# Two stacked graph attention layers: loads, tile writes and one PSUM bank reordered at the start and the end of the kernel

## Chip, cores and metric

The kernel runs on one NeuronCore of a Trainium2 chip. The metric is device time in microseconds from start to end of one execution. A program of TensorE (matmul), VectorE (DVE), ScalarE (ACT), GpSimd (POOL) and SyncE (SP, which only issues transfers) is written out by hand, with semaphores between the engines.

## What is computed

x is 32 graphs of 256 nodes with 256 features, float32; adj is 32 masks of 256 by 256, int32. Two layers of the same form follow each other, each with its own weights:

```
Q, K, V = x @ Wq, x @ Wk, x @ Wv
sc  = where(adj == 0, -inf, Q @ K.T / sqrt(256));  w = softmax(sc)
y   = x + (w @ V) @ Wo + bo
x   = (y - mean(y)) * rsqrt(var(y) + 1e-5) * gamma + beta
```

## The kernel before

**Folded weights and split numbers.** The kernel folds Wk and Wq into one matrix A and Wv and Wo into one matrix C for each layer (combine_weights, L488). Scores are then x A^T x^T and the values x C. Each float32 operand of a large matmul is split into a rounded high half (ScalarE, a copy to fp32r) and a low half (VectorE or GpSimd, the difference), and a product is three matmuls: low by high, high by low, high by high.

**Items and slots.** An item is one graph in one layer. item_order lists 64 items: the first eight graphs of layer 0, graphs 0 and 1 of layer 1, then in turn two graphs of layer 0 and two of layer 1, and six graphs of layer 1 at the end. Each engine runs a loop over 64 slots, slot(k), in which it works on several items at different stages, always in the same order. In slot k TensorE turns prob of item k-2 (turn, L591) where that isn't left to VectorE, projects h for a later item (project or project_pair, L512 to L529), makes the scores and values of item k (L574) and the weighted average of item k-2 (L617). Items 10 to 61 (PAIRED) are projected two at a time: item n's even slot makes one half of h for both, the odd slot the other half (project_pair with r = 0 or 1). All of these go through the bank ps_h; ps_pt takes the turned prob. For even items from 8 to 56 (BY_BLOCKS) prob isn't turned on TensorE: VectorE transposes 32 by 32 blocks (blocks_of_prob, L960), SyncE writes them to DRAM and reads them back turned (L417 to L422 and L434 to L439), ScalarE and GpSimd split them.

**Between the layers.** Layer 0's result of a graph is x_mid. The steps after the average of item j are: the residual sum on VectorE (slot j+3), the normalisation on ScalarE, the beta add on GpSimd (add_beta, slot j+4, beta_slot), which gives x_mid, VectorE's block transpose (blocks_of_mid, block_slot: j+5, but j+4 for items 54 and 55, which are "prompt"), SyncE's write to DRAM and its four reads back into xt_mid (L412 to L433), ScalarE's high half xt_hi (high_half_of_x, L691) and GpSimd's low half xt_lo (L1032). The program's names in the trace follow the buffers: x_mid lives in the buffers of the weights, so `w_WqT<-normal,beta` is a beta add and `blocks<-w_WqT` its block transpose.

**What sets the order.** Nothing is planned at run time: the order is that of the functions slot(k) of the five engines. SyncE issues all transfers on one queue and waits in order, so a wait for one tile holds back every transfer that stands behind it. The start has a list of loads by hand (L379 to L400); the later loads of xt, x and adj stand in SyncE's slot(k) and wait until their buffer is free (L404 to L411). x_first (L162) says whether the halves of a later item's x are made first or last in a slot on ScalarE and GpSimd.

Of the kernel before, what the change touches and what calls it, by code (L numbers as in the profile page):

```python
# [62 lines left out]
def gnn_two_layers(nc, x, x_t, adj, weights, out):  # L63
# [12 lines left out]
    BEFORE_LAST_X = (POS[0, B - 2], POS[0, B - 1])  # L76
    BY_BLOCKS = [k for k in range(8, 58) if k % 2 == 0]
# [53 lines left out]
    def block_slot(j):  # L131

        return beta_slot(j) if prompt(j) else beta_slot(j) + 1
# [28 lines left out]
    def x_first(n, k):  # L162

        return ORDER[n][0] == 0 or 14 <= n < 60 or n == PAIRED.stop
# [20 lines left out]
    with ExitStack() as ctx:  # L185
# [144 lines left out]
        def h_bank(k):  # L330

            if k == 0:
                return ps_sv[1][:, :, 0, :]
            return ps_xt[:] if k == 1 else ps_h[:]
# [23 lines left out]
        def _(sp):  # L358
# [19 lines left out]

            load_weight(0, "WqT", qk_loaded)  # L379
# [14 lines left out]
            load_adj(2)  # L394
            load_weight(1, "WvT", vo_loaded)
            load_weight(1, "Wo", vo_loaded)
            load_x(2)
            load_adj(3)
# [3 lines left out]
            def slot(k):  # L402
                it, old = item(k), item(k - 2)
                if it.layer == 0 and ORDER[k][1] + 4 < B:  # L404
                    wait_items(sp, xt_lo_done, it)
                    load(xt_in[it.b4], xt_rows[it.b + 4], xt_loaded[it.b4])
# [47 lines left out]
        def _(pe):  # L454
# [64 lines left out]
            def project_pair(it, r):  # L519

                wait_items(pe, xt_lo_done, it, lag=r - 1)
                wait_items(pe, h_lo_done, it, lag=1)
                rows, first = slice(r * P, (r + 1) * P), it.n8 - r
                terms = [(a, xt, f) for f in range(DC)
                         for a, xt in ((a_lo, xt_hi_all), (a_hi, xt_lo_all), (a_hi, xt_hi_all))]
                for i, (a, xt, f) in enumerate(terms):
                    last = nc.tensor.matmul(ps_h[:], a[it.layer][:, f, rows], xt[:, first:first + 2, f, :],  # L527
                                            start=(i == 0), stop=(i == len(terms) - 1))
                last.then_inc(h_psum, 1)  # L529
# [44 lines left out]
            def scores_and_values(it, k):  # L574

                if k == 4:
                    pe.wait_ge(w_lo_done, C_READY[1])
                wait_items(pe, h_lo_done, it, lag=1 - h_ready(k))
                wait_items(pe, v_lo_done, it, lag=2)
                xh, xl, hh, hl = xt_hi[it.n8], xt_lo[it.n8], hc_hi_all, hc_lo_all  # L580
                for c in range(LC):
                    rows = slice(c * P, (c + 1) * P)
                    terms = [(u, w, f) for f in range(DC) for u, w in ((xl, hh), (xh, hl), (xh, hh))]
                    for i, (u, w, f) in enumerate(terms):
                        last = nc.tensor.matmul(ps_sv[it.n2][:, c, :, :], u[:, f, rows], h_and_c(w, k, f),  # L585
                                                start=(i == 0), stop=(i == len(terms) - 1))
                    last.then_inc(sv_psum[c], 1)
                    if k == PAIRED.start - 1 and c == 0:
                        project_pair(item(PAIRED.start + 1), 1)

            def turn(it):  # L591

                wait_items(pe, prob_done, it)
                if it.n == EXTRA:
                    wait_items(pe, h_lo_done, item(PAIRED.stop - 1))
                elif it.n > 0:
                    pe.wait_ge(pt_lo_done, TURNS[it.n] - 1)
                transpose4(pt_bank(it), prob[it.n2]).then_inc(pt_psum, 1)
# [34 lines left out]
            def slot(k):  # L633
# [10 lines left out]
                if k == 3:  # L644
                    combine_weights(1, 1)
                if k > 0:
                    scores_and_values(it, k)
                else:
                    first_values()
                for old in turned(k):  # L650
# [19 lines left out]
        def _(act):  # L670
# [31 lines left out]
            def high_half_of_h(it, k):  # L702
                if k in PAIRED:
                    high_half(it, h_psum, hc_hi[h_set(k)][:, it.n2, 0:2, :], ps_h[:], h_hi_done)
                else:
                    high_half(it, h_psum, h_half(hc_hi_all, k), h_bank(k)[:], h_hi_done)
# [41 lines left out]
            def slot(k):  # L748
# [24 lines left out]
                if k == 3:  # L773
                    split_c(1)
                for c in range(LC):
# [9 lines left out]
                    if k == PAIRED.start - 1 and c == 0:  # L785
                        high_half_of_h(item(PAIRED.start + 1), PAIRED.start + 1)
                last.then_inc(v_hi_done, 1)
                if k == LAST:
# [21 lines left out]
        def _(dve):  # L810
# [26 lines left out]
            def low_half_of_h(it, k):  # L837
                if k in PAIRED:
                    low_half(it, h_hi_done, hc_lo[h_set(k)][:, it.n2, 0:2, :], ps_h[:],
# [80 lines left out]
            def slot(k):  # L920
# [8 lines left out]
                for mid in mid_blocks(k):  # L929
                    blocks_of_mid(mid)  # L930
# [8 lines left out]
                if k == PAIRED.start - 1:  # L939
                    low_half_of_h(item(PAIRED.start + 1), PAIRED.start + 1)  # L940
# [9 lines left out]
                if k == 3:  # L950
                    split_c(1)
                if by_blocks(it):
                    blocks_of_prob(it)
                low_half(it, v_hi_done, v_lo[it.n3][:], ps_sv[it.n2][:, :, 1, :], v_hi[it.n3][:], v_lo_done)

# [60 lines left out]
        def _(pool):  # L1016
# [69 lines left out]
            def slot(k):  # L1086
# [9 lines left out]
                for old in at(beta_slot, k):  # L1096
                    if prompt(old.n):
                        add_beta(old)
                bias_of_x(it, k)
                for old in at(beta_slot, k):  # L1100
                    if not prompt(old.n):
# [47 lines left out]
```

## Time and profile before

| | us |
|---|---|
| median of 3 runs | 409.04 (408.83 to 409.29) |
| the profiled execution | 409.53 |
| its span, first to last instruction | 407.7 |
| busy: TensorE, VectorE, GpSimd, ScalarE | 389.1, 343.9, 321.3, 318.2 |
| mean granted clock of TensorE | 0.992 of full |

The profile is one execution of the program. Busy time of TensorE counts matmuls as modelled; they overlap, so a busy TensorE is not one at its peak. In the timeline an instruction's row gives its start, its duration, engine, line, the tile written and those read, and in brackets the idle time of the engine before it with the instruction that ended that time. PE is TensorE, DVE VectorE, ACT ScalarE, POOL GpSimd, and SPq is SyncE's queue of transfers.

### The profile page before, as it was taken

Reading aid. Unit: us, or ns where it says so; the run is one execution under the profiler, and the core shown is the slowest. Engines: PE = TensorE matmul, PEld = TensorE weight load, DVE = VectorE, ACT = ScalarE, POOL = GpSimd, SP = SyncE. Lnnn points to the kernel's source line nnn. Section 1 sums busy time; section 2 is a strip of 40 time slices with the busy share of each in tenths; the row PEclk is TensorE's granted clock in tenths of the full one; section 3 lists DMA queues with packets and bytes.
Section 4 is the critical chain, followed back from the end, with each engine's and each line's share of the span. In section 5 each row is a group of like instructions: output and inputs, shape, how many; then the busy total and the mean of one; then the engine's idle time right before and its main releaser. Section 6 shows DMA issues by size and latency. Waiting matters only on the chain. (4 is left out here: it accounts for less than half of the span.)

```text
span 407.7 us, 8347 instructions
## 1 busy us (share of the span) xinstructions
PE 389.1 (95%) x2206; PEld 339.8 (83%) x2206; DVE 343.9 (84%) x1229; ACT 318.2 (78%) x963; POOL 321.3 (79%) x286
## 2 busy tenths in 40 slices
PE   7989998899999999999999999999999999979992
PEld 7978997687888888888888888888888888868891
DVE  1548999798898979999898988899898998859897
ACT  3457768769988887879888897889888887858783
POOL 0636677788989888998989898998989898666682
PEclk9999999999999999999999999999999999989998
DMA  8983146455555646565656555566555352422122
GB/s 244 330 257 126 41 149 208 153 155 189 187 190 179 207 137 199 168 187 192 186 177 207 187 185 149 176 194 198 179 183 182 105 165 74 136 80 91 51 80 78
DMA packets 78975, 66.88 MB, mean 164 GB/s; under 512 B 6864, under 2 KB 71632, under 8 KB 78928
## 3 DMA queue, kind: packets, MB, share of 16 engines
q1 hardware_dynamic: 78928, 66.35, 51.6%
q8 instruction: 18, 0.29, 0.4%
q14 instruction: 29, 0.24, 0.2%
HBM read 42.99 MB, written 23.33 MB: 163 GB/s over the span
## 5 line engine op out<-in xcount | busy, mean ns | idle before, releaser
L777 ACT ACTIVATE prob<-ps_sv,neg_max 128x256 f32<-128x256 f32 x128 | 60.7, 474 | 53.7 <-DVE neg_max L886 53.6
L585 PE MATMUL ps_sv<-hc_hi,xt_lo 128*128 128x512 f32 x252 | 99.2, 394 | 0.0
L585 PE MATMUL ps_sv<-hc_lo,xt_hi 128*128 128x512 f32 x252 | 98.3, 390 | 0.0
L585 PE MATMUL ps_sv<-hc_hi,xt_hi 128*128 128x512 f32 x252 | 98.2, 390 | 0.0
L886 DVE CUSTOM_DVE_ANT_0 ps_sv<-ps_sv,mask 128x256 f32<-128x256 f32 x128 | 54.4, 426 | 17.2 <-PE ps_sv L585 17.0
L1039 POOL TENSOR_TENSOR xt_lo<-xt_in,xt_hi 128x512 fp32r<-128x512 f32 x31 | 40.4, 1303 | 32.1 <-ACT xt_hi L700 31.9
L738 ACT ACTIVATE normal<-centred,rstd 128x256 f32<-128x256 f32 x124 | 56.4, 509 | 5.6 <-POOL rstd L1083 5.6
L1036 POOL TENSOR_TENSOR xt_lo<-xt_mid,xt_hi 128x512 fp32r<-128x512 f32 x32 | 41.9, 1310 | 20.8 <-ACT xt_hi L696 20.8
L585 PEld LDWEIGHTS ps_sv<-hc_hi,xt_hi 128*128 128x128 f32 x252 | 47.4, 188 | 10.1
L585 PEld LDWEIGHTS ps_sv<-hc_hi,xt_lo 128*128 128x128 f32 x252 | 47.5, 189 | 9.8
L835 DVE TENSOR_TENSOR v_lo<-ps_sv,v_hi 128x512 fp32r<-128x512 f32 x64 | 43.2, 675 | 14.7 <-ACT v_hi L784 14.7
L585 PEld LDWEIGHTS ps_sv<-hc_lo,xt_hi 128*128 128x128 f32 x252 | 47.5, 189 | 9.7
L1083 POOL TENSOR_TENSOR rstd<-var_eps,minus_half 128x2 f32<-128x2 f32 x64 | 45.6, 714 | 6.7 <-DVE var_eps L852 6.7
L784 ACT ACTIVATE v_hi<-ps_sv 128x256 fp32r<-128x256 f32 x128 | 48.5, 379 | 0.0
L527 PE MATMUL ps_h<-xt_hi,a_lo 128*128 128x512 f32 x104 | 43.9, 422 | 4.6 <-POOL xt_lo L1036 2.4
L835 DVE TENSOR_TENSOR hc_lo<-ps_h,hc_hi 128x512 fp32r<-128x512 f32 x62 | 41.9, 675 | 6.7 <-ACT hc_hi L689 5.6
L1077 POOL TENSOR_TENSOR x_bias<-x_in,bo 128x512 f32<-128x512 f32 x32 | 42.0, 1314 | 5.4 <-DVE ps_xt L900 2.7
L1066 POOL TENSOR_TENSOR x_out<-normal,beta 128x512 f32<-128x512 f32 x30 | 38.8, 1296 | 3.5 <-ACT normal L738 3.5
L527 PE MATMUL ps_h<-xt_lo,a_hi 128*128 128x512 f32 x104 | 41.5, 399 | 0.0
L527 PE MATMUL ps_h<-xt_hi,a_hi 128*128 128x512 f32 x104 | 41.3, 397 | 0.0
L475 PE MATMUL ps_o<-v_hi,pt_lo 128*128 128x256 f32 x128 | 36.8, 287 | 2.2 <-DVE pt_lo L835 1.2
L689 ACT ACTIVATE hc_hi<-ps_h 128x512 fp32r<-128x512 f32 x62 | 36.8, 593 | 2.5 <-PE ps_h L475 1.5
(157 smaller groups left out, 1127.4 us busy)
## 6 DMA issues: line engine op xcount, KB each, us to landing
xt_in<-in_x_t_dram SPq DMA_DIRECT2D x32, 256.0 KB, 3.2
adj_in<-in_adj_dram SPq DMA_DIRECT2D x32, 256.0 KB, 4.1
x_in<-in_x_dram SPq DMA_DIRECT2D x32, 256.0 KB, 3.9
bounce<-blocks SPq DMA_DIRECT2D x32, 256.0 KB, 3.1
xt_mid<-bounce SPq DMA_DIRECT2D x128, 64.0 KB, 2.1
out_dram<-x_out SPq DMA_DIRECT2D x30, 256.0 KB, 2.4
p_bounce<-p_blocks SPq DMA_DIRECT2D x25, 256.0 KB, 2.1
w_WvT<-p_bounce SPq DMA_DIRECT2D x52, 64.0 KB, 2.0
```

Source lines behind the costliest of these rows:

```text
L527: last = nc.tensor.matmul(ps_h[:], a[it.layer][:, f, rows], xt[:, first:first + 2, f, :], start=(i == 0), stop=(i == len(terms) - 1))
L585: last = nc.tensor.matmul(ps_sv[it.n2][:, c, :, :], u[:, f, rows], h_and_c(w, k, f), start=(i == 0), stop=(i == len(terms) - 1))
L738: last = nc.scalar.activation(normal[it.n2][:, c, :], centred[it.n2][:, c, :], ACT.Identity, scale=rstd[it.n2][:, c:c + 1])
L777: last = nc.scalar.activation(prob[it.n2][:, c, :], ps_sv[it.n2][:, c, 0, :], ACT.Exp, scale=-1.0, bias=neg_max[it.n2][:, c:c + 1], accum_ ...
L784: last = nc.scalar.activation(v_hi[it.n3][:, c, :], ps_sv[it.n2][:, c, 1, :], ACT.Copy)
L835: nc.vector.tensor_tensor(dst, src, hi.bitcast(F32), ALU.subtract).then_inc(done, 1)
L886: nc.vector.tensor_tensor_reduce(out=ps_sv[it.n2][:, c, 0, :], in0=ps_sv[it.n2][:, c, 0, :], in1=mask[it.mask][:, c, :], scale=1.0, scalar ...
L1036: nc.gpsimd.tensor_tensor(by_block(xt_lo[it.n8]), of_blocks(xt_mid[it.b2]), by_block(xt_hi[it.n8]).bitcast(F32), ALU.subtract).then_inc(xt ...
L1039: nc.gpsimd.tensor_tensor(xt_lo[it.n8][:], xt_in[it.b4][:], xt_hi[it.n8][:].bitcast(F32), ALU.subtract).then_inc(xt_lo_done, 1)
L1066: nc.gpsimd.tensor_tensor(x_out[it.b2][:], normal[it.n2][:], per_row(beta[1]), ALU.add).then_inc(out_done, 1)
L1077: nc.gpsimd.tensor_tensor(x_bias[it.n3][:], src[:], per_row(bo[it.layer]), ALU.add).then_inc(x_bias_done, 1)
L1083: nc.gpsimd.tensor_tensor(rstd[it.n2][:], var_eps[it.n2][:], minus_half[:], ALU.pow).then_inc(rstd_done, 1)
```

## The change

At the start: xt (x transposed) of graphs 4 and 5 is loaded from within the list of loads rather than from slots 0 and 1, and adj of graph 3 before x of graph 2. The combination of layer 1's Wv and Wo on TensorE and its split on ScalarE and VectorE move from ahead of slot 3's scores and probabilities to behind them. For items 0 to 3, 50 and 51 (QUICK), GpSimd's beta add stands ahead of the bias add of the slot, VectorE's block transpose moves from the head of the next slot to near the end of the same slot, and SyncE's write and, where it follows directly, its reads move with it. For item 11 (BESIDE) the second half of the pair's h is projected into ps_pt behind slot 9's scores, not into ps_h between their halves, with its splits moved behind the values' on ScalarE and VectorE; turn of item 9 now waits for that low half. The halves of x of items 60, 61 and 63 are made first in their slots.

```diff
+    QUICK = (0, 1, 2, 3, POS[0, B - 4], POS[0, B - 3])
+    BESIDE = PAIRED.start + 1
@@ def block_slot(j):
-        return beta_slot(j) if prompt(j) else beta_slot(j) + 1
+        return beta_slot(j) if prompt(j) or j in QUICK else beta_slot(j) + 1
@@ def x_first(n, k):
-        return ORDER[n][0] == 0 or 14 <= n < 60 or n == PAIRED.stop
+        return ORDER[n][0] == 0 or n >= 14
@@ def h_bank(k):
+            if k == BESIDE:
+                return ps_pt[:]
             return ps_xt[:] if k == 1 else ps_h[:]
@@ sync
+            def load_next_xt(it):
+                wait_items(sp, xt_lo_done, it)
+                load(xt_in[it.b4], xt_rows[it.b + 4], xt_loaded[it.b4])
...
             load_adj(2)
+            load_next_xt(item(0))
             load_weight(1, "WvT", vo_loaded)
             load_weight(1, "Wo", vo_loaded)
+            load_adj(3)
             load_x(2)
-            load_adj(3)
+            load_next_xt(item(1))
             load_x(3)
             load_vectors(1)
             def slot(k):
...
-                if it.layer == 0 and ORDER[k][1] + 4 < B:
-                    wait_items(sp, xt_lo_done, it)
-                    load(xt_in[it.b4], xt_rows[it.b + 4], xt_loaded[it.b4])
+                if k > 1 and it.layer == 0 and ORDER[k][1] + 4 < B:
+                    load_next_xt(it)
@@ tensor: project_pair
-                wait_items(pe, h_lo_done, it, lag=1)
+                if it.n == BESIDE:
+                    pe.wait_ge(pt_lo_done, TURNS[BESIDE - 4])
+                else:
+                    wait_items(pe, h_lo_done, it, lag=2 if it.n == BESIDE + 1 else 1)
...
-                    last = nc.tensor.matmul(ps_h[:], ...
+                    last = nc.tensor.matmul(h_bank(it.n), ...
@@ tensor: scores_and_values
-                    if k == PAIRED.start - 1 and c == 0:
-                        project_pair(item(PAIRED.start + 1), 1)
@@ tensor: turn
+                    if it.n == BESIDE - 2:
+                        wait_items(pe, h_lo_done, item(BESIDE))
@@ tensor: slot
-                if k == 3:
-                    combine_weights(1, 1)
                 if k > 0:
                     scores_and_values(it, k)
                 else:
                     first_values()
+                if k == 3:
+                    combine_weights(1, 1)
+                if k == PAIRED.start - 1:
+                    project_pair(item(BESIDE), 1)
@@ scalar: slot (and vector: slot in the same way with low_half_of_h)
-                if k == 3:
-                    split_c(1)
                 for c in range(LC):
...
-                    if k == PAIRED.start - 1 and c == 0:
-                        high_half_of_h(item(PAIRED.start + 1), PAIRED.start + 1)
                 last.then_inc(v_hi_done, 1)
+                if k == 3:
+                    split_c(1)
+                if k == PAIRED.start - 1:
+                    high_half_of_h(item(BESIDE), BESIDE)
@@ vector: slot
                 for mid in mid_blocks(k):
-                    blocks_of_mid(mid)
+                    if mid.n not in QUICK:
+                        blocks_of_mid(mid)
...
+                for mid in mid_blocks(k):
+                    if mid.n in QUICK:
+                        blocks_of_mid(mid)
                 if by_blocks(it):
                     blocks_of_prob(it)
                 low_half(it, v_hi_done, v_lo[it.n3][:], ...
@@ gpsimd: slot
                 for old in at(beta_slot, k):
-                    if prompt(old.n):
+                    if prompt(old.n) or old.n in QUICK:
                         add_beta(old)
                 bias_of_x(it, k)
                 for old in at(beta_slot, k):
-                    if not prompt(old.n):
+                    if not prompt(old.n) and old.n not in QUICK:
                         add_beta(old)
```

## Rows read from the trace of the kernel before

**Rows 1.** The page: span, and busy time of each engine.
```profile
span 407.7 us, 8347 instructions
PE 389.1 (95%) x2206; PEld 339.8 (83%) x2206; DVE 343.9 (84%) x1229; ACT 318.2 (78%) x963; POOL 321.3 (79%) x286
```
**Rows 2.** Timeline of TensorE: matmuls with idle time ahead of them.
```profile
27.45 0.39 PE L475 MATMUL ps_o<-v_hi,pt_lo 128*128 128x256 f32 x1 [1.19 <-DVE pt_lo L835]
31.28 0.45 PE L499 MATMUL ps_sv<-w_Wo,w_WvT 128*128 128x256 f32 x1 [0.27 <-DVE v_lo L835]
...
63.14 0.39 PE L475 MATMUL ps_h<-xt_hi,a_lo 128*128 128x256 f32 x1 [1.05 <-POOL xt_lo L1036]
73.83 0.47 PE L527 MATMUL ps_h<-xt_hi,a_lo 128*128 128x512 f32 x1 [1.63 <-DVE hc_lo L835]
90.36 0.47 PE L527 MATMUL ps_h<-xt_hi,a_lo 128*128 128x512 f32 x1 [0.57 <-DVE hc_lo L835]
95.44 0.39 PE L475 MATMUL ps_o<-v_hi,pt_lo 128*128 128x256 f32 x1 [0.73 <-POOL pt_lo L1045]
...
360.31 0.80 PE L527 MATMUL ps_h<-xt_hi,a_lo 128*128 128x512 f32 x1 [2.44 <-POOL xt_lo L1036]
386.88 0.39 PE L475 MATMUL ps_h<-xt_hi,a_lo 128*128 128x256 f32 x1 [0.64 <-POOL xt_lo L1036]
```
**Rows 3.** Windows: stretch, length, busy time by engine, granted clock, DMA share, GB/s.
```profile
120.00:300.00 180.00, 179.86 (x999) 156.63 (x998) 160.43 (x591) 153.36 (x467) 161.50 (x141) 1.00 0.58 181
...
357.00:363.00 6.00, 3.56 (x14) 2.84 (x13) 3.17 (x16) 3.51 (x10) 3.37 (x4) 0.77 0.35 107
```
**Rows 4.** Timeline of TensorE around slots 58 and 59.
```profile
365.89 0.39 PE L585 MATMUL ps_sv<-hc_hi,xt_hi 128*128 128x512 f32 x1
366.11 0.28 PE L475 MATMUL ps_o<-v_hi,pt_lo 128*128 128x256 f32 x1
...
367.90 0.48 PE L527 MATMUL ps_h<-xt_hi,a_lo 128*128 128x512 f32 x1
...
372.10 0.28 PE L475 MATMUL ps_xt<-v_hi,pt_lo 128*128 128x256 f32 x1
```
**Rows 5.** Timeline at the start: two issues on SyncE's queue, then ScalarE.
```profile
10.46 0.47 SPq L360 DMA_DIRECT2D adj_in<-in_adj_dram  x1
...
17.56 1.75 SPq L360 DMA_DIRECT2D xt_in<-in_x_t_dram  x3
...
25.55 0.63 ACT L700 ACTIVATE xt_hi<-xt_in 128x512 fp32r<-128x512 f32 x1 [2.50 <-DMA xt_in<-in_x_t_dram]
```
**Rows 6.** Timeline of slots 7 to 9: GpSimd, VectorE and ScalarE.
```profile
59.82 1.29 POOL L1061 TENSOR_TENSOR w_Wo<-normal,beta 128x512 f32<-128x512 f32 x1
59.88 1.52 DVE L979 TENSOR_SCALAR mask<-adj_in 128x512 bf16<-128x512 int32 x1
61.11 0.63 ACT L696 ACTIVATE xt_hi<-xt_mid 128x512 fp32r<-128x512 f32 x1 [1.38 <-DMA xt_mid<-bounce]
...
74.19 2.55 POOL L1036 TENSOR_TENSOR xt_lo<-xt_mid,xt_hi 128x512 fp32r<-128x512 f32 x2
```
**Rows 7.** Timeline of slots 56 to 59: SyncE's queue, ScalarE, GpSimd, VectorE.
```profile
353.80 0.34 SPq L422 DMA_DIRECT2D p_bounce<-p_blocks  x1
...
354.71 1.93 SPq L432 DMA_DIRECT2D xt_mid<-bounce  x4
...
358.29 0.63 ACT L696 ACTIVATE xt_hi<-xt_mid 128x512 fp32r<-128x512 f32 x1 [1.72 <-DMA xt_mid<-bounce]
...
362.45 1.27 POOL L1045 TENSOR_TENSOR pt_lo<-w_WvT,pt_hi 128x512 fp32r<-128x512 f32 x1 [1.54 <-ACT pt_hi L713]
...
365.00 0.71 DVE L958 STREAM_TRANSPOSE blocks<-w_WqT 128x512 f32<-128x512 f32 x1 [2.72 <-POOL w_WqT L1061]
365.64 0.65 DVE L835 TENSOR_TENSOR hc_lo<-ps_h,hc_hi 128x512 fp32r<-128x512 f32 x1
...
370.12 0.67 DVE L835 TENSOR_TENSOR pt_lo<-ps_pt,pt_hi 128x512 fp32r<-128x512 f32 x1
```

More of the change, by code:

```diff
@@ L526, in project_pair @@
                 for i, (a, xt, f) in enumerate(terms):
-                    last = nc.tensor.matmul(ps_h[:], a[it.layer][:, f, rows], xt[:, first:first + 2, f, :],
+                    last = nc.tensor.matmul(h_bank(it.n), a[it.layer][:, f, rows], xt[:, first:first + 2, f, :],
                                             start=(i == 0), stop=(i == len(terms) - 1))
@@ L703, in high_half_of_h @@
                 if k in PAIRED:
-                    high_half(it, h_psum, hc_hi[h_set(k)][:, it.n2, 0:2, :], ps_h[:], h_hi_done)
+                    high_half(it, h_psum, hc_hi[h_set(k)][:, it.n2, 0:2, :], h_bank(k), h_hi_done)
                 else:
@@ L838, in low_half_of_h @@
                 if k in PAIRED:
-                    low_half(it, h_hi_done, hc_lo[h_set(k)][:, it.n2, 0:2, :], ps_h[:],
+                    low_half(it, h_hi_done, hc_lo[h_set(k)][:, it.n2, 0:2, :], h_bank(k),
                              hc_hi[h_set(k)][:, it.n2, 0:2, :], h_lo_done)
@@ L938, in slot @@
                 mask_scores(it, 0)
-                if k == PAIRED.start - 1:
-                    low_half_of_h(item(PAIRED.start + 1), PAIRED.start + 1)
                 for old in summed(k):
@@ L949, in slot @@
                     split_a()
-                if k == 3:
-                    split_c(1)
+                for mid in mid_blocks(k):
+                    if mid.n in QUICK:
+                        blocks_of_mid(mid)
                 if by_blocks(it):
@@ L954, in slot @@
                 low_half(it, v_hi_done, v_lo[it.n3][:], ps_sv[it.n2][:, :, 1, :], v_hi[it.n3][:], v_lo_done)
+                if k == 3:
+                    split_c(1)
+                if k == PAIRED.start - 1:
+                    low_half_of_h(item(BESIDE), BESIDE)
             def turn_blocks(dst, src):
```

## The prediction

> **What bounds the kernel now.** I began with the page's span and busy times [rows 1]: TensorE is busy for 389.1 of 407.7 us. So 18.6 us of it are idle, and the question is where. The second view is TensorE's timeline, of which I kept each instruction that stood still for more than 0.1 us [rows 2]. Leaving out the first 8 us and all after the last matmul, there are ten stalls; the group shows the eight that matter here. Six of them stand before 100 us, two after 350 us. Between 120 and 300 us TensorE is busy for 179.86 of 180 us [rows 3]: the middle can't be made faster by a new order. In that stretch VectorE has 19.6 us to spare and GpSimd 18.5, some 0.6 us for each of the 31 slots; both are near the bound, and they decide what comes next when a stall goes.
>
> A stall costs more than the idle time printed. Matmuls overlap: one of 512 columns starts at 365.89 and lasts 0.39 us, yet the next starts 0.22 us later [rows 4]. So each stall is printed about 0.16 us short. The stall at 360.31 costs more still. It is the longest, 2.44 us, and the granted clock around it is 0.77 [rows 3]: TensorE fell to the lower of its two levels, 1.2 GHz, and the first matmul behind it took 0.80 us against 0.47 at 73.83 [rows 2]. From it to the first matmul of that slot's average, 366.11, are 5.80 us; the same 18 matmuls a slot later, 367.90 to 372.10, took 4.20 us [rows 4]. The lower clock costs 1.60 us, and the place as a whole 2.44 + 0.16 + 1.60 = 4.20 us.
>
> **The change part by part.** No instruction is added or removed on a compute engine and no byte on a queue. Only places, one bank and two waits change. Times are in the trace of before; "slot n" is the n-th pass of the loop.
>
> *x of graph 4 and 5 (slot 2).* ScalarE waits 2.50 us for this load, until 25.55, and VectorE's pt_lo and TensorE's average wait behind it. The load was issued at 17.56, 8.0 us before it was used [rows 5]. It now follows graph 2's adj, issued at 10.46 for some 0.5 us, so it goes at about 11.0; with the same 8.0 us it is there at 19.0, against 23.05 when ScalarE is free. The weights of layer 1, x of graphs 2 and 3 and the vectors move back by one or two transfers; each is first used after 25 us. SyncE now waits for xt_lo of graphs 0 and 1 inside this list, but both are done before it arrives there. The stall at 27.45 goes, 1.19 + 0.16. So does the one at 31.28, 0.27 + 0.16: its combine_weights waited for v_lo, and now stands behind the scores. **1.78 us.** Next late would be the split of that product, for slot 4's scores: it ends some 1.8 us before they start.
>
> *First four x_mid a slot sooner (slots 4 to 7).* The stall at 63.14 (1.05 + 0.16) waits for xt_lo of item 9, which waits for ScalarE's xt_hi at 61.11, which waits 1.38 us for its DMA [rows 6]. The beta add now stands ahead of the bias add, the block transpose moves from the head of the next slot to the tail of this one, and the write and reads are issued there: the tile lands some 4 us sooner. In return SyncE waits for the transpose in slot 4 before it can issue slot 5's loads of xt, x and adj; they slip from 33 us to about 48, and are first used at 58 to 64. Next late is GpSimd itself: in slot 7 its beta add ran from 59.82 for 1.29 us [rows 6]; with the two adds exchanged it begins the pair about 0.4 us sooner, and xt_lo ends at 62.0 where TensorE wants it at 63.14 - 1.21 = 61.9. I leave 0.12 us. **1.09 us.**
>
> *Half of the first pair's h in ps_pt (slot 9).* The stall at 73.83 (1.63 + 0.16) is the projection of item 11 in the middle of slot 9's scores, waiting for ps_h. In ps_pt, behind the scores, it needs pt_lo of item 7 alone, done by then, and turn(9), which now waits for its low half, comes a slot and a half later. Next late: slot 10's projection needs xt_lo of items 12 and 13. GpSimd makes both in one piece, 74.19 for 2.55 us [rows 6]. TensorE would want it at 76.2 (the first half of the scores ends at 72.0; the second half, the projection and the average take 1.4 us each); GpSimd ends at 76.7, and by exchanging work in slots 7 and 8 gains a little. I take a new wait of 0.40 us, between 0 and 1.4 (the latter if GpSimd does not move up with TensorE after the stall at 63.14). **1.39 us.**
>
> *Slot 12.* The stalls at 90.36 and 95.44 (0.57 + 0.73 + 0.32) are of VectorE and GpSimd being behind, after VectorE had to wait in slot 9 for the interrupted scores. No edit names them. VectorE no longer waits there, so I expect three quarters back, with bounds 0 and 1.62: **1.2 us.**
>
> *Items 50 and 51 a slot sooner, and x first for items 60, 61, 63 (slots 54 to 62).* SyncE writes p_blocks at 353.80, after its wait for ScalarE's prob, and only then reads graph 29's x_mid back at 354.71; ScalarE waits for that to 358.29, TensorE to 360.31 [rows 7, 2]. Now the block is transposed, written and read in slot 55, where no p_blocks stands between: it lands near 353. The stall goes, but others are close behind. In slot 58 VectorE stands 2.72 us for GpSimd's beta add of item 54, transposes it at 365.00, makes h_lo at 365.64, and after masking, v_lo and the residual makes pt_lo at 370.12 [rows 7]. GpSimd's add follows its pt_lo at 362.45. I replayed this chain with ScalarE's DMA wait gone: GpSimd's pt_lo starts at 360.4 or somewhat sooner, the transpose ends near 363, h_lo 363.7, pt_lo 368.2, where TensorE wants them at 363.6 and 367.9. So VectorE's chain moves up by about 2.5 us where TensorE could by 4.20; its spare 1.3 us in slot 59 (pt_lo ends at 370.8, used at 372.10) lets TensorE gain 3.8 there, and a wait of 0.5 for slot 60's pt_lo brings that to 3.3. Item 63's xt_lo, first in slot 61, is a further gain: the stall at 386.88, 0.64 + 0.16, goes; it leaves 0.3 for pt_lo in slot 62. **3.8 us** for both, against 5.0 for the two stalls in full. In slot 54 the reads of p_blocks come about 1.1 us later behind the sooner read of x_mid; the average that they feed has 0.4 us of spare over GpSimd's order, and I cost it at nothing.
>
> Sum: 1.78 + 1.09 + 1.39 + 1.2 + 3.8 = 9.3 us. The profiled execution took 409.53 us, 1.83 around its span of 407.7; the median of the runs is 409.04, 0.5 below. All terms are differences, so I take them off the median: **399.7 us.**
>
> One behaviour could give part of this back. The mask of slot 7 starts at 59.88 and takes 1.52 us beside a GpSimd add that began at 59.82 and took 1.29 [rows 6]: it ends 0.3 us after the add, as if it had stood for it. A mask that starts beside a new add pays up to 1.3 us. The Trainium skill, SBUF — State Buffer, section "SBUF: two separate sides", says that the port pair which VectorE and GpSimd share is locked by whichever starts first, for the whole of its instruction. By that rule the exchanged adds only change which masks pay; the trace agrees with the rule here.
>
> **The rivals.**
> *A. The end is held by another chain.* The add of item 54, its transpose and h_lo still hold TensorE in slot 58, for instance since p_blocks' reads come late. If the wait stays as long as the one of before the clock falls again and the end gives only item 63's 0.8: 409.04 - 5.46 - 0.8 = 402.8. For: VectorE's 2.72 us wait has a releaser other than the late x. Against: prob, p_blocks and ScalarE's normal all stood behind the same DMA wait.
> *B. All gaps close and nothing is late:* 1.35 + 0.43 + 1.21 + 1.79 + 1.62 + 4.20 + 0.80 = 11.4, so 397.6. Against: VectorE's and GpSimd's thin margins.
> *C. The masks lose at the port.* Two masks of slots 4 to 7 that pay 1.3 us more, on the path: 402.3. Against: VectorE is spared a transpose at the head of each of these slots.
> *D. Slower: VectorE falls behind for good.* The late transposes and h_lo of item 11 put VectorE behind in slot 10, and the 1.30 us of slots 12's waits repeat in each of the 23 pairs that follow: up to 30 us lost, less 8 gained; it is slower from seven pairs on. Against: VectorE's 0.6 us a slot to spare dissolve a lag within a few slots, as they do after 95.44 us, where no stall above 0.2 us follows until 360.
> *E. The change doesn't do what it says:* the sooner loads and writes sit in SyncE's ordered list, and a wait ahead of each keeps it at its old time. Then only the bank's 1.4 us remain, 407.6.
>
> **How the numbers follow.** My forecast with its own spread, 398.3 to 401.5, has 0.60; A 0.17; B 0.11; C 0.06; E 0.03; D 0.03. The range 397.5 to 403.0 takes in B, A and C, and the bounds of the unknown waits. About 0.2% is what a measurement of this kernel tells from no change: 0.8 us. Faster by over that 0.96, same 0.01, slower 0.03.
>
> **What would show it.** Right: no TensorE stall at slot 2 (ScalarE's xt_hi without a DMA wait), none above 0.3 us at slots 8 and 9, a granted clock of 1.00 throughout the last 50 us until the final average, and in slots 58 to 60 waits of TensorE for h_lo or pt_lo from VectorE of 0.2 to 0.8 us. Wrong: a DMA wait of ScalarE at xt_hi in slots 7 or 57, a stall of over 2 us near 350, or repeated TensorE waits between 100 and 300 us.

## The result and the profile after

| | before | after |
|---|---|---|
| median, us | 408.84 (408.05 to 409.29, 6 runs) | 404.81 (404.16 to 407.70, 6 runs) |
| the profiled execution, and its span | 409.53, 407.7 | 407.70, 405.9 |
| mean granted clock of TensorE in it | 0.992 | 0.991 |

The ratio is 0.9922, 95% interval 0.9899 to 0.9944: 3.2 us faster (2.3 to 4.1; the two medians differ by 4.0). The forecast of 399.7 had the direction and not the size, and the time lies above its range of 397.5 to 403.0. The profiled execution is the slowest of its six, so the two spans differ by only 1.8 us.

The page of the changed kernel: span, busy times, and the slices of 10.15 us for TensorE, its clock, and the bytes moved.
```profile
span 405.9 us, 8347 instructions
PE 388.8 (96%) x2206; PEld 339.7 (84%) x2206; DVE 342.8 (84%) x1229; ACT 319.3 (79%) x963; POOL 321.6 (79%) x286
...
PE   7999999799999999999999999999999999999982
...
PEclk9999999989999999999999999999999999999998
...
GB/s 252 324 297 10 137 149 143 169 158 209 187 175 207 185 127 201 184 190 193 171 207 199 168 180 157 184 190 175 205 188 190 97 153 111 136 91 80 53 78 78
```
Two slices stand out. In the fourth (30 to 41 us) the queue moves 10 GB/s. In the ninth (81 to 91 us) the clock is lower, where before it was full.

The timeline of TensorE after the change, each instruction with idle time ahead of it that matters here; it answers to [rows 2].
```profile
8.83 0.38 PE L561 MATMUL ps_sv<-xt_hi,a_lo 128*128 128x256 f32 x1 [1.53 <-DVE xt_lo L850]
...
74.44 0.50 PE L540 MATMUL ps_h<-xt_hi,a_lo 128*128 128x512 f32 x1 [0.51 <-POOL xt_lo L1055]
81.80 0.58 PE L485 MATMUL ps_o<-v_hi,pt_lo 128*128 128x256 f32 x1 [2.93 <-POOL pt_lo L1064]
82.18 0.42 PE L485 MATMUL ps_o<-v_lo,pt_hi 128*128 128x256 f32 x1
...
95.84 0.39 PE L485 MATMUL ps_o<-v_hi,pt_lo 128*128 128x256 f32 x1 [1.00 <-POOL pt_lo L1064]
...
371.37 0.66 PE L469 MATMUL ps_h<-ident,prob 128*128 128x128 f32 x4 [0.78 <-ACT prob L790]
...
389.40 0.38 PE L485 MATMUL ps_xt<-v_hi,pt_lo 128*128 128x256 f32 x1 [1.05 <-DVE pt_lo L850]
...
397.05 0.39 PE L485 MATMUL ps_h<-v_hi,xt_lo 128*128 128x256 f32 x1 [0.65 <-DVE v_lo L850]
```
The stalls at 27.45, 31.28, 63.14, 73.83, 360.31 and 386.88 of before are gone, as forecast. A new one stands at 81.80, the average of item 8: 2.93 us, and then a slow stretch. The matmuls behind it take 0.42 us each where those at full clock take 0.28. I compared the starts of the same work in both traces. Just ahead of the new stall the changed kernel was 3.57 us ahead; a slot later it was 0.97 us behind. So this one place took 4.54 us: 3.15 of waiting and 1.4 at the lower of the two clock levels. (The first matmul in these rows starts at 8.83, where before it started at 7.78: this execution began 1.05 us late.)

Who made it wait? ScalarE, then SyncE's queue, and VectorE, which made the tile.
```profile
79.78 0.63 ACT L728 ACTIVATE pt_hi<-w_WvT 128x512 fp32r<-128x512 f32 x1 [3.49 <-DMA w_WvT<-p_bounce]
...
93.81 0.63 ACT L728 ACTIVATE pt_hi<-w_Wo 128x512 fp32r<-128x512 f32 x1 [1.79 <-DMA w_Wo<-p_bounce]
```
```profile
42.84 0.34 SPq L426 DMA_DIRECT2D bounce<-blocks  x1
44.87 1.77 SPq L442 DMA_DIRECT2D xt_mid<-bounce  x4
46.68 0.43 SPq L364 DMA_DIRECT2D xt_in<-in_x_t_dram  x1
...
55.85 0.47 SPq L426 DMA_DIRECT2D bounce<-blocks  x1
61.30 1.75 SPq L442 DMA_DIRECT2D xt_mid<-bounce  x4
...
64.60 0.47 SPq L426 DMA_DIRECT2D bounce<-blocks  x1
69.01 1.75 SPq L442 DMA_DIRECT2D xt_mid<-bounce  x4
70.80 0.43 SPq L364 DMA_DIRECT2D x_in<-in_x_dram  x1
71.28 0.47 SPq L364 DMA_DIRECT2D adj_in<-in_adj_dram  x1
71.79 0.47 SPq L432 DMA_DIRECT2D p_bounce<-p_blocks  x1
75.29 1.75 SPq L448 DMA_DIRECT2D w_WvT<-p_bounce  x4
```
```profile
66.33 0.70 DVE L977 STREAM_TRANSPOSE p_blocks<-prob 128x512 f32<-128x512 f32 x1
```
VectorE has item 8's p_blocks ready at 67.0. SyncE writes it at 71.79, 4.8 us later, because that write stands in SyncE's order behind three things: the round trip of x_mid 3 (written at 64.60, read at 69.01), its four reads (1.8 us) and two loads (1.0 us). In the kernel before, the same stretch of SyncE's queue was this.
```profile
46.79 0.34 SPq L416 DMA_DIRECT2D bounce<-blocks  x1
48.82 1.76 SPq L432 DMA_DIRECT2D xt_mid<-bounce  x4
...
66.56 0.43 SPq L360 DMA_DIRECT2D x_in<-in_x_dram  x1
67.04 0.47 SPq L360 DMA_DIRECT2D adj_in<-in_adj_dram  x1
67.55 0.47 SPq L416 DMA_DIRECT2D bounce<-blocks  x1
70.18 0.34 SPq L422 DMA_DIRECT2D p_bounce<-p_blocks  x1
71.16 1.78 SPq L432 DMA_DIRECT2D xt_mid<-bounce  x4
```
```profile
69.44 0.71 DVE L958 STREAM_TRANSPOSE p_blocks<-prob 128x512 f32<-128x512 f32 x1
```
There p_blocks went out between x_mid 3's write and its reads, while the round trip ran, at 70.18, right after VectorE had it ready at 70.15. So TensorE moved up by 3.6 us and VectorE's p_blocks by 3.1, and the write moved back by 1.6. In the changed kernel's second execution (the first experiment below), which began 1.4 us sooner, the write is at 70.15: there it did not move back, but it did not move up with the engines either.

The second row of ScalarE shows the same thing two slots later. The 1.00 us of TensorE at 95.84 is item 10's average, and ScalarE had waited 1.79 us for item 10's p_blocks to be read back. In the kernel before, ScalarE had no such wait there.

A second thing is to be seen in these rows. The time from a write of x_mid to its first read is 2.03 us at 42.84, where the queue was empty, and 5.45 and 4.41 us at 55.85 and 64.60, where four reads and three loads had been issued just ahead (before, 3.56 at 52.82 and 3.74 at 61.02). The number ahead was the same before, so it doesn't explain why the 5.45 is the longest; that stays open. Before, too, SyncE issued nothing for a while, from 34.4 to 46.79. What is new is that slot 5's three loads now stand behind that wait: eleven loads go out between the first write and p_blocks, where before it was eight (the slice of 10 GB/s is SyncE waiting for slot 4's transpose). The Trainium skill, DMA: Bandwidth & Descriptors, section "Queues, rings and completion order", says that each DMA engine consumes the descriptors of a ring in the ring's order; that the times are longer behind queued transfers agrees with it.

### The profile page after: what moved, and what is told of

Read it like the earlier page. It is cut to its first block and busy times, and to the rows that moved or that the text cites. A ratio compares the mean times of both kernels' runs of the same rounds, so it can differ in the third digit from the quotient of the medians.

```text
span 405.9 us, 8347 instructions
## 1 busy us (share of the span) xinstructions
PE 388.8 (96%) x2206; PEld 339.7 (84%) x2206; DVE 342.8 (84%) x1229; ACT 319.3 (79%) x963; POOL 321.6 (79%) x286
## 5 line engine op out<-in xcount | busy, mean ns | idle before, releaser
L540 PE MATMUL ps_h<-xt_hi,a_lo 128*128 128x512 f32 x102 | 42.4, 416 | 0.5 <-POOL xt_lo L1055 0.5
L540 PE MATMUL ps_h<-xt_lo,a_hi 128*128 128x512 f32 x102 | 40.2, 394 | 0.0
L540 PE MATMUL ps_h<-xt_hi,a_hi 128*128 128x512 f32 x102 | 40.0, 392 | 0.0
```

Of the source, the lines that this page charges most:

```text
L540: last = nc.tensor.matmul(h_bank(it.n), a[it.layer][:, f, rows], xt[:, first:first + 2, f, :], start=(i == 0), stop=(i == len(terms) - 1))
```

## The experiments

Every kernel was timed beside the kernel before. "Stall" is TensorE's idle time ahead of one instruction in its timeline. A difference between two ratios times 409 us is given as a difference in us; its own 95% interval is about 1.2 to 1.7 us to each side.

**The changed kernel again.** No edit.

> The changed kernel once more, as the yardstick of this group. In its first profile TensorE's first projection began at 8.83 us (7.78 before) because its first loads landed later, and it stood 2.93 us for item 8's average with the clock down behind it. If the late start is chance, it comes out near 7.8 us here; if the stall at item 8's average is made by the order of SyncE's queue, it is here again, between 2 and 3.5 us, and the median is 404 to 405.

405.22 us, ratio 0.9930 (0.9902 to 0.9958). The profiled execution is 3.4 us shorter than the other one: first matmuls 1.4 us sooner, the stall of item 8's average 2.56 us, and this time no lower clock. TensorE's row, and SyncE's queue from x_mid 3's write on:
```profile
80.63 0.39 PE L485 MATMUL ps_o<-v_hi,pt_lo 128*128 128x256 f32 x1 [2.56 <-POOL pt_lo L1064]
```
```profile
63.19 0.47 SPq L426 DMA_DIRECT2D bounce<-blocks  x1
67.37 1.75 SPq L442 DMA_DIRECT2D xt_mid<-bounce  x4
...
70.15 0.47 SPq L432 DMA_DIRECT2D p_bounce<-p_blocks  x1
73.71 1.75 SPq L448 DMA_DIRECT2D w_WvT<-p_bounce  x4
```
So the stall belongs to the kernel, and the lower clock behind it to some executions.

**The loads of slots 5 to 8 behind the writes and reads of x_mid.**
```diff
                 it, old = item(k), item(k - 2)
-                [loads of the slot]
+                if k not in range(5, 9): [loads of the slot]
                 ...
                 [write of x_mid, write and reads of p_blocks, reads of x_mid]
+                if k in range(5, 9): [loads of the slot]
```


> Slots 5 to 8: SyncE's loads of xt, x and adj stand behind that slot's write and reads of x_mid and p_blocks, not ahead of them. Theory 1 (the write of each x_mid, and then of p_blocks of item 8, stands in the queue behind 512 or 768 KB of loads, and SyncE waits out that round trip four slots in a row): round trips of the writes fall from 4 to 5.4 us to about 2.3, ScalarE no longer waits for p_blocks of item 8, the 2.93 us stall and its lower clock go, and the time falls by 3 to 4.5 us against the changed kernel. Theory 2 (item 8's turned prob is late since TensorE simply reaches its average sooner than the chain of block transpose, write and reads can follow): the stall stays above 1.5 us and less than 1 us is gained. Theory 3 (the later loads are themselves missed): new waits for x_in, adj or xt_in, slower than the changed kernel.

407.97 us, ratio 0.9988 (0.9965 to 1.0011): slower than the changed kernel, and my expectation failed. The loads come just as closely ahead of the next slot's write, so the round trips of x_mid 2 and 3 still take 3.7 and 4.3 us. p_blocks is written at 68.78, but with three loads just ahead its own round trip takes 4.26 us, and item 8's stall is still 2.15. Item 10's p_blocks fare worse: TensorE stands 3.29 us at 95.09, with a lower clock behind it, since ScalarE waits for their reads.
```profile
93.06 0.63 ACT L734 ACTIVATE pt_hi<-w_Wo 128x512 fp32r<-128x512 f32 x1 [3.24 <-DMA w_Wo<-p_bounce]
```
Moving the loads within their slot moves the wait from one tile to the next.

**Item 63's x last again.**
```diff
-        return ORDER[n][0] == 0 or n >= 14
+        return ORDER[n][0] == 0 or 14 <= n < LAST
```


> As the changed kernel, but the halves of item 63's x are made last in slot 61, as before. Theory 1 (in the changed kernel GpSimd, rid of xt_lo of item 63 there, runs x_bias and x_out beside VectorE's four centring instructions, which took 3.75 us against 2.69, and VectorE's pt_lo of item 61 then kept TensorE 1.05 us): the four take 2.7 us again, the 1.05 us stall goes, the 0.64 us stall at the projection of item 63 comes back, and the time is within 0.5 us of the changed kernel. Rival (the sooner x of item 63 is worth its 0.8 us): 0.8 us slower.

405.53 us, ratio 0.9928 (0.9905 to 0.9951): the same as with it. The 1.05 at pt_lo goes, and the 0.64 at xt_lo of before comes back. This part trades one wait for another.

**Only x_mid 0 and 1 sooner (of the first four).**
```diff
-    QUICK = (0, 1, 2, 3, POS[0, B - 4], POS[0, B - 3])
+    QUICK = (0, 1, POS[0, B - 4], POS[0, B - 3])
```


> As the changed kernel, but only items 0 and 1 (and 50, 51) are written to DRAM a slot sooner; items 2 and 3 as before. Theory 1 (SyncE's four waits in a row are the cause): with two fewer of them in slots 6 and 7, and the loads of those slots issued without a wait for the transpose, p_blocks of item 8 is written sooner; but in slot 8 the write of item 3's x_mid stands ahead of it again, so the 2.93 us stall shrinks and may not vanish: 1 to 3.5 us faster than the changed kernel. Theory 2 (the chain is merely too slow for TensorE): no change in the stall.

403.0 us, ratio 0.9869 (0.9838 to 0.9900), 2.5 us better than the changed kernel timed beside it (0.9930). p_blocks is written at 66.83 and item 8's stall is gone; 1.05 us stand at 73.81 for xt_lo.

**The loads one or two slots ahead of their place.** SyncE issues the loads of slots 5 and 6 in slot 4, of 7, 8 and 9 in slots 5, 6 and 7; the rest is the changed kernel.
```diff
+    LOADS_IN = {4: [4, 5, 6], 5: [7], 6: [8], 7: [9], 8: [], 9: []}
...
-                it, old = item(k), item(k - 2)
-                [loads of item(k) and item(k - 2)]
+                for j in LOADS_IN.get(k, [k]):
+                    [loads of item(j) and item(j - 2)]
```


> As the changed kernel, but SyncE issues the loads of slots 5 and 6 in slot 4 ahead of its wait for the first block transpose, and those of slots 7, 8 and 9 one or two slots ahead, so that none waits behind a write of x_mid. Theory 1, restated after the run with late loads (the queue is nearly empty from 30 to 42 us, since SyncE stands at the wait; the loads it holds back are then bunched ahead of the four writes and of p_blocks of item 8): the writes' round trips fall to 2 to 3 us, p_blocks of item 8 is written by 68.5 us, its stall of 2.2 to 2.9 us goes with any lower clock, and the wait for xt_lo of item 13 (0.5 to 1.1 us) too: 3 to 5 us faster than the changed kernel, 400 to 402 us. Rival (the chain of transpose, write and reads is too slow for TensorE in any order): under 1 us gained.

401.42 us, ratio 0.9821 (0.9794 to 0.9848). The stalls at xt_lo and at item 8 are gone. One part of what I expected failed: the four round trips of x_mid did not fall to 2 to 3 us, they took 2.41, 4.15, 5.72 and 3.56. Its SyncE queue, and the first two stalls of its TensorE after the start:
```profile
36.04 0.37 SPq L365 DMA_DIRECT2D xt_in<-in_x_t_dram  x1
...
62.95 0.47 SPq L429 DMA_DIRECT2D bounce<-blocks  x1
66.51 1.75 SPq L445 DMA_DIRECT2D xt_mid<-bounce  x4
68.32 0.42 SPq L435 DMA_DIRECT2D p_bounce<-p_blocks  x1
71.15 1.73 SPq L451 DMA_DIRECT2D w_WvT<-p_bounce  x4
```
```profile
84.97 0.47 PE L543 MATMUL ps_h<-xt_hi,a_lo 128*128 128x512 f32 x1 [0.52 <-DVE hc_lo L853]
...
90.07 0.39 PE L488 MATMUL ps_o<-v_hi,pt_lo 128*128 128x256 f32 x1 [0.74 <-POOL pt_lo L1067]
```
p_blocks goes out right behind x_mid 3's reads. The changed kernel's second execution began at the same time as this one (the matmul at 8.83 above starts at 7.41 and 7.44), so their rows can be set side by side: p_blocks is read back at 71.15 instead of 73.71. Of these 2.56 us, x_mid 3's sooner write makes 0.24, its shorter round trip 0.62, the two loads no longer in between 0.97, and p_blocks' own shorter round trip (2.83 against 3.56) 0.73. The same edits now give 7.3 us. What is left is the pair 0.52 and 0.74, the stalls at 90.36 and 95.44 of before [rows 2] with nearly the same sizes.

**Both of these.** The early loads and only x_mid 0 and 1 sooner.

> Both edits: loads issued ahead as in the kernel with early loads, and only items 0 and 1 (with 50 and 51) written a slot sooner. If either edit alone removes the same stall, the two together gain no more than the better one: 400 to 402.5 us. If the waits for items 2 and 3 cost something besides the bunched loads, it is 1 us or more faster than early loads alone.

402.14 us, ratio 0.9840 (0.9814 to 0.9867). Not to be told from the early loads with all four.

**The start's loads undone.** The lists of loads and slots 0 and 1 are those of before; all else is the changed kernel.

> As the changed kernel, but xt of graphs 4 and 5 and adj of graph 3 are loaded where they were before. My step: the stalls at slots 2 and 3 come back, 1.78 us in all, of which 0.43 is the combination of weights, which stays moved: 1.2 to 1.5 us more in slot 2. If slot 10's stall for item 8 is set by SyncE's queue and not by TensorE, a TensorE that arrives 1.4 us later waits 1.4 us less there, and the time is the same as the changed kernel's within 0.6 us; if it is independent, 1.3 us slower.

406.46 us, ratio 0.9943 (0.9922 to 0.9963). The stall in slot 2 is back, 1.09 us at 26.81, yet item 8's did not shrink: 2.81 us, with a lower clock. TensorE arrives later, but so does all that SyncE waits for. The start's part is worth 0.5 to 0.9 us here by the ratios, which with their interval can't be told from nothing. This trace also has a stall of 1.16 us in the middle, at 304.63, that no other one has: ScalarE waited 1.52 us for p_blocks' reads there.

**The bank undone.** Item 11's half is made between slot 9's scores in ps_h, as before.

> As the changed kernel, but item 11's half of h goes to ps_h in the middle of slot 9's scores, as before. My step: the 1.63 us stall comes back in slot 9. Theory 1: the p_blocks of item 8 come when SyncE's queue lets them, so the stall in slot 10 shrinks by what TensorE loses in slot 9, and the time is within 0.6 us of the changed kernel: the bank's gain was given back. Rival: 1.4 us slower.

405.8 us, ratio 0.9926 (0.9902 to 0.9951): no different from the changed kernel. The stall is back (0.94 at 69.76), and item 8's is 1.81 instead of 2.6 to 3.3. What the bank gains is waited away a slot later.

**Early loads, and x_mid 6 and 7 turned to blocks late on VectorE.**
```diff
+    LATE_BLOCKS = (6, 7)
...
-                    if mid.n not in QUICK:
+                    if mid.n not in QUICK + LATE_BLOCKS:
                         blocks_of_mid(mid)
...
-                    if mid.n in QUICK:
+                    if mid.n in QUICK + LATE_BLOCKS:
                         blocks_of_mid(mid)
```


> As the early-loads kernel (401.42), but VectorE turns x_mid 6 and 7 into blocks behind the centring of slots 11 and 12 instead of ahead of the mask. My theory of the pair that stayed (0.52 at hc_lo, 0.74 at pt_lo): VectorE's row of work in slot 11 (blocks 0.62, mask 1.52 beside GpSimd's add, hc_lo) is too long, and the second stall is the first one's late mask_scores passed on through ScalarE's xt_hi and GpSimd's pt_lo. Then 0.62 less ahead of hc_lo takes the 0.52 away and most of the 0.74: 400.2 to 400.6. The rival, that the second stall is GpSimd's own backlog (x_bias, add, rstd, xt_lo, pt_lo), keeps the 0.74: 400.9. If the mask merely stretches, nothing changes: 401.4.

400.05 us, ratio 0.9787 (0.9761 to 0.9814), 1.4 us less than the early loads alone, a difference that lies within its own interval of 1.6. The 0.52 at hc_lo goes, and 0.55 stay at pt_lo (0.74). So the first of the pair was VectorE's row of work. The second changed its cause. With the early loads alone ScalarE did not wait for item 10's p_blocks; now TensorE and ScalarE are sooner, and it does:
```profile
87.02 0.63 ACT L732 ACTIVATE pt_hi<-w_Wo 128x512 fp32r<-128x512 f32 x1 [0.55 <-DMA w_Wo<-p_bounce]
```
In the next kernel, which is the same up to here, ScalarE's wait is missing, and TensorE's stall is missing too. So with the tile in time the second stall goes with the first, as its echo; GpSimd's own backlog would have kept 0.74. What remained in this trace was again a tile of SyncE's queue. That rests on one trace of each.

**The same, and item 59's centring, normalisation and last add a slot later.**
```diff
                 mask_scores(it, 1)
+                if k == LAST - 1: centre(item(EXTRA), EXTRA)
                 for old in summed(k):
-                    centre(old, old.n)
+                    if old.n != EXTRA: centre(old, old.n)
...
[ScalarE's normalise and GpSimd's add_beta of item 59 in the same way]
```


> The kernel with blocks 6 and 7 late, and item 59's centring, normalisation and last add moved one slot later, behind the masked scores of slot 62 on VectorE, behind the values of slot 62 on ScalarE, behind the deviation on GpSimd. My theory of the 1.05 stall at pt_lo (item 61): four centrings of 0.94 beside GpSimd's x_bias and x_out stand ahead of it on VectorE. With two of them gone pt_lo comes 1.5 to 1.9 sooner and the stall goes: 1.0 less than the kernel with blocks late alone, if the chain behind it (item 63's) takes it; the 0.65 at v_lo stays. The rival, that ScalarE's row (squares, pt_hi) is next, leaves 0.3 to 0.5 of it; if item 59's add, now behind, holds GpSimd's deviation or the last results, the end gives back up to 1.0 and the time is the same.

400.46 us, ratio 0.9783 (0.9757 to 0.9809). In the trace the 1.05 at pt_lo is gone and the last one, at v_lo, is 1.00 instead of 0.65; the times don't tell the kernel from the one above. Its VectorE makes four centrings at once, now with GpSimd idle until 382.37; the changed kernel makes four beside GpSimd's adds. First this kernel, then the changed one on both engines.
```profile
380.42 1.67 DVE L885 SCALAR_TENSOR_TENSOR centred<-y,neg_mean,gamma 128x256 f32<-128x256 f32 x4
```
```profile
382.69 3.75 DVE L878 SCALAR_TENSOR_TENSOR centred<-y,neg_mean,gamma 128x256 f32<-128x256 f32 x4
```
```profile
383.16 1.56 POOL L1096 TENSOR_TENSOR x_bias<-w_WqT,bo 128x512 f32<-128x512 f32 x1
384.68 1.48 POOL L1085 TENSOR_TENSOR x_out<-normal,beta 128x512 f32<-128x512 f32 x1
```
Four such instructions take 1.67 us alone and 3.75 beside the two adds.

**None of x_mid 0 to 3 sooner.** `QUICK = (POS[0, B - 4], POS[0, B - 3])`; the loads, the bank and the end stay.

> The changed kernel, but x_mid 0 to 3 are bounced as late as before the change (the loads, the bank and the end stay). My theory: the stall near 62 us (1.0 to 1.1) is back, but item 8's average no longer waits behind the bunched loads (2.6 to 3.3 gone), as with 0 and 1 alone (403.0): 403.5 to 404.3, so that x_mid 0 to 3 sooner costs 1 us or more net in this place. My prediction's reading, that it gives 1.09: 406 or more.

402.91 us, ratio 0.9857 (0.9838 to 0.9876): 2.7 to 3.0 us better than the changed kernel. Moving x_mid 0 to 3 sooner, for which I had counted 1.09 us of gain, costs this much. Of the stall that it was to remove only 0.51 us are back. In this kernel p_blocks, ready at 67.13, goes out at once and ahead of x_mid 3's reads:
```profile
67.15 0.34 SPq L432 DMA_DIRECT2D p_bounce<-p_blocks  x1
67.70 1.76 SPq L442 DMA_DIRECT2D xt_mid<-bounce  x4
```

**Early loads, the end undone.** QUICK without its last two, item 60, 61 and 63's x as before.

> The early-loads kernel (401.42) with the end undone: x_mid of the last two but three graphs not sooner, item 63's x behind, as before the change. It prices the end alone, with no stall ahead of it. The prediction's term: 3.8, so 405.2. The traces so far: the stall of 2.44 with a lower clock and the 0.64 come back, 0.78 and 1.05 go: 2.7, so 404.1.

402.6 us, ratio 0.9856 (0.9834 to 0.9878): 1.4 us more than the early loads, just its interval. Its profiled execution, 403.99, has the old stall and a lower clock:
```profile
353.50 0.80 PE L543 MATMUL ps_h<-xt_hi,a_lo 128*128 128x512 f32 x1 [2.71 <-POOL xt_lo L1058]
```
Against the early loads' trace TensorE is 1.15 us sooner ahead of the end and 3.06 later behind it: 4.2 us, of which 2.9 are of the lower clock (the six matmuls of the projection took 2.93 us in all against 1.63, the twelve of the scores 4.48 against 2.88). The other three took 402.3 to 402.8.

**The end alone, on the kernel before.** QUICK with its last two, and x_first as changed; nothing else.

> The kernel before with the end's part of the change alone (graphs 12 and 13's first-layer result to DRAM a slot sooner, item 63's x first). The prediction's term: 3.8 less than before. What the undone end showed: the profiled pair says 4.2 of which 2.9 is the lower clock behind the stall near 353 us, the medians say 1.4. If the lower clock follows the stall in few runs only, 1.2 to 1.6 less than before by the medians; if it follows in most, 3 to 4.

406.1 us, ratio 0.9944 (0.9923 to 0.9966): 2.3 us (1.4 to 3.1). The new waits are those of the changed kernel, 0.79 for prob and 1.04 for pt_lo. (Items 50 and 51 are graphs 28 and 29, not 12 and 13.)

**Early loads, none of x_mid 0 to 3 sooner.**

> The early-loads kernel, but x_mid 0 to 3 to DRAM as late as before the change. Prices x_mid 0 to 3 sooner where no load stands in their way. The prediction's term: 1.09 more than the early-loads kernel. My theory now: the changed kernel without them had a stall of 0.51 there, and the early-loads kernel has none, so 0.5 to 1.1 more than it (401.9 to 402.5 against 401.4). A rival: the sooner writes are worth nothing at all once the loads are early, 401.2 to 401.6, as the kernel with only 0 and 1 sooner (402.14) hardly differs.

404.73 us, ratio 0.9892 (0.9867 to 0.9917), 1.4 us more than with the loads at the places of the changed kernel (0.9857), little more than the interval of 1.3. The loads that slot 4 takes over now stand ahead of x_mid 0's write: its round trip takes 3.49 us, against 2.04 there. Two stalls are back that the early loads alone don't have:
```profile
54.26 0.36 PE L488 MATMUL ps_h<-xt_hi,a_lo 128*128 128x256 f32 x1 [0.50 <-issue]
...
61.49 0.39 PE L488 MATMUL ps_h<-xt_hi,a_lo 128*128 128x256 f32 x1 [0.95 <-POOL xt_lo L1058]
```

**The early loads again,** beside the last two.

> The early-loads kernel once more, beside the other two on the same chip: 401.4, the base that the others' terms are read against.

401.67 us, ratio 0.9821 (0.9795 to 0.9846), as the first time. One of its six executions took 782.16 us, with a clock of 1.00; nothing here explains it. Against it the sooner x_mid 0 to 3 are worth 2.9 us by the ratios and 1.5 by the two profiled executions (403.43 against 401.95). More than my theory's 0.5 to 1.1, and by the ratios not nothing. But a part of it is what the early loads cost a kernel whose x_mid are late: against the kernel with neither of the two (0.9857) both together gain 1.5 us.

## Why the prediction was wrong

**The step that failed** is the second part, "First four x_mid a slot sooner". It named the wait that SyncE takes on in slot 4 and the loads that slip from 33 to 48 us (they were issued at 46.68), and costed both at nothing, since the loads are first used at 58 to 64. I asked only when the slipped loads are needed, and not what they are in front of. In the same queue stand x_mid's round trips and, in slot 8, item 8's p_blocks, whose place behind x_mid 3's reads I never looked up. Two cures show it, and in both traces item 8's stall is gone: taking the loads out of the way gives 4.1 to 4.5 us (0.9821 against 0.9930 and 0.9922), and undoing the part, which puts x_mid 3's reads behind p_blocks' write again and takes slot 5's loads from behind the wait, gives 2.7 to 3.0. The part has both signs: sooner x_mid 0 to 3 cost about 2.8 us with the loads where they were, and gain 1.5 to 2.9 with the loads early. What the order and what the loads each cost in the second cure wasn't tried apart; in the first, the side by side rows give the loads between the reads and p_blocks 0.97 of 2.56 us.

The forecast gain was 9.3 us, the measured one 3.2. Item 8's place accounts for 4.1 to 4.5 of the difference. The rest lies in slot 12, which gave none of its 1.2, and in the end, which gave 1.5 less than its 3.8; the parts don't add up exactly, since a part upstream is waited away at item 8.

**The other terms.** *Loads of the start, 1.78:* both stalls went, and from slot 1's scores to slot 4's TensorE gained 1.97 us by the traces; but it is waited away at item 8 in this kernel, and undoing the loads costs only 0.5 to 0.9 us. *The bank, 1.39:* TensorE gained 1.14 there by the traces (the new wait for xt_lo was 0.67 in all against my 0.40) and lost it at item 8. Right where I looked, nothing in the sum. *Slot 12, 1.2:* wrong. The 0.57 went, and in place of the 0.73 stood 1.00 for another reason, item 10's p_blocks. With the loads early the pair came back as 0.52 and 0.74. So it wasn't a lag from slot 9; for the first it was VectorE's own row in slot 11, and moving 0.62 us of transposing behind it removed it. The second went with it in the one trace of two where item 10's p_blocks were in time. *The end, 3.8:* the mechanism was right, and the size too large. The waits behind were 0.78 for ScalarE's prob and 1.05 for pt_lo, against my 0.5 and 0.3. The end alone gave 2.3 us, and 2.6 in the pair of profiled executions.

**The clock.** I counted 1.60 us for the lower clock at 360.31 as certain, since the one profile had it. In the changed kernel it followed the stall of 2.93 us and not that of 2.56, of two executions of one program. The term should have had a chance beside it, and a lower clock can come in a new place, as it did at 81.80.

**The rivals.** E was wrong: loads and writes did move. A and B gave the end too little and too much. D did not come: no stall above 0.2 us follows from 96 to 371 us. C had the sign of the port wrong: the masks of slots 6 and 7 took 0.81 and 0.82 us at 51.14 and 57.19 against the 1.53 (at 52.71) and 1.52 of before [rows 6]. The add that they meet had begun 0.8 us ahead of them and ends during them; each mask still ends 0.3 us after it, as before. A mask that did not have to stand for an add took 0.40 (at 46.68 of before), so the one that paid most paid 1.1 us and not the 1.3 of the prediction. The Trainium skill, SBUF — State Buffer, section "SBUF: two separate sides", has the port pair of VectorE and GpSimd locked for the whole of an instruction by whichever starts first; the masks here and the centrings, 0.42 us each alone and 0.94 beside adds, agree with it. A and E had SyncE's order in them, as late reads at the end and as a wait that keeps the sooner transfers at their old time; none had it holding back p_blocks at the start. My own sign of a wrong forecast, "a DMA wait of ScalarE at xt_hi in slots 7 or 57", was close: ScalarE waited 1.91 us at an xt_hi of slot 9 and 3.49 us at pt_hi in slot 10.

## What to carry to other kernels

Before a transfer is moved in a queue that waits in order, write out what stands behind it and, for each, when its consumer will now want it; a consumer that gets faster needs its tile sooner. A wait added to the queue's engine holds back loads that could go out into an idle queue, and they come back ahead of the next round trip through DRAM: issue loads ahead of such a wait as far as their buffers are free, but not ahead of a tile that is ready. A gain upstream is only a gain if the next transfer moves with it; undoing one part at a time showed parts worth 1 to 2 us at their place and little or nothing in the total. And when a stall is cured, look at the next tile from the same queue: here item 10's came right behind item 8's.

## What the runs showed of the hardware

A write to DRAM of 256 KB took 2.03 us to its first read on an empty queue and 3.0 to 5.7 us behind four reads and two or three loads. TensorE's lower clock followed idle stretches of 2.44, 2.71, 2.81, 2.93, 3.29 and 3.31 us in the profiled executions, also one of 1.81 (0.9 us after its end, with the bank undone), but not those of 2.56 and 2.15: the length of the stall alone doesn't decide it. A mask took 0.40 us where it stood for no add of GpSimd's, and 1.52 where it started 0.06 us behind one, ending 0.3 us after it. Four centrings whose inputs lie in SBUF took 1.67 us alone and 3.75 beside GpSimd's adds.
